# Tile 0's norm, router and gates moved ahead of the weight splits, and tile 6's packed block stored in two halves

**Profiler page.** One profiled execution on the slowest core, in us unless ns is written; L12 is line 12 of the kernel. 1 busy time (PEld: TensorE's weight loads), 2 busy tenths in 40 slices (PEclk: granted clock), 3 DMA queues, 4 the chain that ended last, 5 costly groups with the idle time before them and its releaser, 6 DMA issues.

```text
span 911.2 us, 11908 instructions
## 1 busy us (share of the span) xinstructions
PE 815.4 (89%) x3810; PEld 627.9 (69%) x3810; DVE 618.1 (68%) x1166; ACT 490.4 (54%) x768; POOL 481.7 (53%) x508
## 2 busy tenths in 40 slices
PE   5998797688858999899989999999999999999996
PEld 3776584576547767776777678767876886766664
DVE  2777975677357768776876687767767767677352
ACT  3877147042744466357535653574466447667553
POOL 0059696577523744983586345435644454266333
PEclk9998799589959999999999999999999999999999
DMA  3143606300302030003000400120020000000000
GB/s 127 47 115 96 184 2 178 111 12 1 82 0 82 1 82 1 1 0 93 1 1 2 116 0 2 27 66 0 0 69 23 0 0 12 1 0 13 1 12 12
DMA packets 37727, 35.81 MB, mean 39 GB/s; under 512 B 1584, under 2 KB 30512, under 8 KB 37680
## 3 DMA queue, kind: packets, MB, share of 16 engines
q1 hardware_dynamic: 37680, 35.22, 13.8%
HBM read 21.85 MB, written 13.37 MB: 39 GB/s over the span
## 4 chain that ended last, share of the span: by engine, by line
PE 56%; DVE 15%; issue 10%; POOL 10%; ACT 6%; DMA 2%; POOLq 0%; DVEq 0%; ACTq 0%; SPq 0%
PE bank L408 56%; POOL tpm L1105 2%; POOL tmp L1102 2%; POOL fbl L1161 2%; POOL acc L1169 2%; DVE sexp L1401 2%; DVE spread L1385 1%; DVE yg L1411 1%; DVE m L1446 1%; POOL fbl L1192 1%; ACT L1056 1%; DMA pack<-pk 1%; POOL fal L1200 1%; DVE fah L1631 1%; DMA ws<-in_wf 1%
## 5 line engine op out<-in xcount | busy, mean ns | idle before, releaser
L975 ACT ACTIVATE hf<-bank 128x512 f32<-128x512 f32 x64 | 38.3, 598 | 178.5 <-PE bank L408 171.1
L1161 POOL TENSOR_TENSOR fbl<-hf,fbh 128x512 fp32r<-128x512 f32 x64 | 81.9, 1280 | 91.1 <-DVE fbh L1574 91.1
L1102 POOL TENSOR_TENSOR tmp<-apm,tpm 128x31 f32<-128x31 f32 (+15 forms) x124 | 77.5, 625 | 52.8 <-DVE apm L1274 45.6
L1192 POOL TENSOR_TENSOR fbl<-hf,fbh 128x512 fp32r<-128x512 f32 x32 | 41.3, 1290 | 103.2 <-DVE fbh L1631 103.2
L408 PEld LDWEIGHTS bank<-pk,spread 128*128 128x128 f32 x640 | 82.3, 206 | 19.6 <-DVE spread L1385 13.8
L408 PE MATMUL bank<-pk,spread 128*128 128x64 f32 x640 | 85.0, 290 | 8.2 <-DVE spread L1385 7.3
L1572 DVE TENSOR_TENSOR fbl<-hf,fbh 128x512 fp32r<-128x512 f32 x64 | 59.5, 930 | 39.3 <-ACT fbh L979 39.2
L1105 POOL TENSOR_TENSOR tpm<-tpm,tmp 128x31 f32<-128x31 f32 (+15 forms) x124 | 77.9, 628 | 9.7
L1169 POOL TENSOR_TENSOR acc<-acc,yg 128x512 f32<-128x512 f32 x48 | 64.4, 1341 | 32.4 <-DVE yg L1411 32.4
L408 PE MATMUL bank<-fal,wfh 128*128 128x512 f32 x160 | 68.3, 427 | 2.7 <-ACT hf L1005 1.6
L1188 POOL TENSOR_TENSOR fal<-hf,fah 128x512 fp32r<-128x512 f32 x32 | 41.7, 1302 | 51.7 <-DVE fah L1626 51.7
(11 more groups left out here) (219 smaller groups left out, 2232.7 us busy)
## 6 DMA issues: line engine op xcount, KB each, us to landing
pack<-pk SPq DMA_DIRECT2D x7, 1280.0 KB, 6.8
pk<-pack SPq DMA_DIRECT2D x7, 1280.0 KB, 7.2
ws<-in_wf SPq DMA_DIRECT2D x11, 256.0 KB, 2.9
xs<-in_xh SPq DMA_DIRECT2D x8, 262.0 KB, 3.6
xt<-in_xh SPq DMA_DIRECT2D x8, 262.0 KB, 3.0
ws<-in_wm SPq DMA_DIRECT2D x8, 256.0 KB, 2.7
tt<-ttp SPq DMA_DIRECT2D x4, 512.0 KB, 2.8
out<-f SPq DMA_DIRECT2D x8, 256.0 KB, 2.5
```

The lines of the kernel that those rows point to most:

```text
L975: A.activation(hf[:, 0, :], bank[4][:, :], ACT.Gelu).then_inc(S["gelu_done"], 1)
L1102: G.tensor_tensor(m, a, r, ALU.mult).then_inc(S["t_mul"], 1)
L1161: G.tensor_tensor(fbl[:, s, :], hf[:, 1, :], f32(fbh[:, s, :]), ALU.subtract)\
L1192: G.tensor_tensor(fbl[:, o, :], hf[:, o % 2, :], f32(fbh[:, o, :]), ALU.subtract)\
```

**Timings so far.**

| | us |
|---|---|
| median of 3 runs (lowest, highest) | 915.89 (913.12, 917.56) |
| the profiled execution, its own time | 913.16 |
| its span | 911.2 |
| PE busy | 815.4 (89%) |
| DVE busy | 618.1 (68%) |
| ACT busy | 490.4 (54%) |
| POOL busy | 481.7 (53%) |

**Reference program.**

```python
x = layernorm(x + delta_rule_attention(x))   # q,k,v = silu(conv4(x @ W.T)); chunks of 32; 4 heads of 32
x = layernorm(x + moe(x))                    # top 2 of 8 experts, hidden 256, exact gelu; computed for all 8
x = layernorm(x + gated_linear_scan(x))      # y[t] = a[t] * y[t-1] + b[t]
x = layernorm(x + ternary_mlp(x))            # silu(g) * u, two 512x512 gelu layers, 512 -> 128

# the part of the first layer that is solved ahead for every chunk
attn = -(k_beta @ k.T) * tri_strict
for i in range(1, 32): attn[i] += attn[i] @ attn
# the router of the second layer
topv, topi = top_k(tokens @ router_w.T, 2);  w = softmax(topv)
for e in range(8): out += gate[:, e] * (gelu(tokens @ w1[e].T) @ w2[e].T)
```

**Change tried.** In `ramp2`, DVE first transposes the next pair's system (`solve_in(2)`) and splits two weight pieces, then does tile 0's head scale, tile 6's rows, `solve_out(1)`, tile 0's norm, top two and gates between the Gram rows, and only then splits the third piece and the next tile's input. PE computes tile 6's beta product already in `ramp1` and its third projection before tile 0's output product, in other banks, so that the first Gram product does not wait for them in the banks of before. The high parts of expert 0's hidden values go to the upper two slots of `fbh`, which now lies behind `fbl`; expert 0's high parts no longer overlap the packed block. Tiles 6 and 7 are stored as two halves of 640 KB, the first after the first eight chunks. `softplus_log`, about 24 operations on one column, moves from before `ramp1` into `ramp3`. SyncE's order in `ramp2` is as before: loads of pieces 15, 16 and 17 stand ahead of the store.

```diff
-        fbh = sb("fbh", [128, FC, W], F32R); fbl = sb("fbl", [128, FC, W], F32R)
+        fbl = sb("fbl", [128, FC, W], F32R); fbh = sb("fbh", [128, FC, W], F32R)
+        def low_slot(e):
+            return (e % 2) * HC
+        def high_slot(e):
+            return ((e + 1) % 2) * HC
+        def project_bank(t, m):
+            return m if t < LEAD else 0 if (t, m) == (LEAD + 1, 2) else 4 + m
+        def beta_bank(t):
+            return 3 if t < LEAD else 1 if t == LEAD + 1 else 7
...
             def store_pack(t):
-                need(sp, "gram_read", 2 * t + 2)
+                c0 = 0
                 need(sp, "kt_done", t + 1)
                 need(sp, "vt_done", t + 1)
+                if t > LEAD:
+                    need(sp, "gram_read", 2 * t + 1)
+                    need(sp, "pk_half", 16 * (t - LEAD - 1))
+                    c0 = 8
+                    sp.dma_start(io["pack"][:, t * CT:t * CT + c0, :, :], pks[t][:, 0:c0, 1:, :])\
+                        .then_inc(S["pk_half"], 16)
+                need(sp, "gram_read", 2 * t + 2)
                 need(sp, "pk_stored", 16 * (t - 1))
-                sp.dma_start(io["pack"][:, t * CT:(t + 1) * CT, :, :], pks[t][:, :, 1:, :]).then_inc(S["pk_stored"], 16)
+                sp.dma_start(io["pack"][:, t * CT + c0:(t + 1) * CT, :, :], pks[t][:, c0:, 1:, :])\
+                    .then_inc(S["pk_stored"], 16)
...
             # PE, ramp1 (end) and ramp2
                 project(s + 1, 0)
+                beta(s + 1)
                 project(s + 1, 1)
...
                 squares(s)
-                beta(s)
+                project(s, 2)
                 attention_out(a)
                 attention_var(a)
-                project(s, 2)
                 gram(s, 0)
                 router(a)
                 gram(s, 1)
                 gate_turn(a)
...
             # PE, dense
+                    if isinstance(m, int) and m == 0:
+                        pe.wait_ge(S["qkv_act"], 3 * (LEAD + 2))
+                        pe.wait_ge(S["bt_ready"], LEAD + 2)
                     delta_wu(a, 0)
                 if isinstance(m, int) and m in (0, 1):
                     pe.wait_ge(S["ws_lo"], WM // PIECE)
                     pe.wait_ge(S["rs_ln"], 2 * (LEAD + 2 + m))
-                    pe.wait_ge(S["gram_read"], 2 * (LEAD + 2 + m))
                 for e in range(E):
                     if m is not None:
                         up(m, e)
+                        if isinstance(m, int) and m in (0, 1) and e == 0:
+                            pe.wait_ge(S["gram_read"], 2 * (LEAD + 2 + m))
                         gate_rows(m, e)
...
             # ACT, ramp2
                 head_ln(a)
+                head_exp(a)
                 norms_ln(s)
-                head_exp(a)
                 norms_exp(s)
+                attention_square(a)
                 key_spread(s, 0)
-                attention_square(a)
                 rstd_ln("1", a, 2, a4)
                 rstd_exp("1", a, a4)
+                A.preload_act_table_set(SILU)
+                heads_in(s, 2)
                 key_spread(s, 1)
-                heads_in(s, 2)
-                beta_in(s)
                 gate_tanh(a)
...
             # ACT, dense
                         if e == 0 and isinstance(m, int) and m in (0, 1):
+                            act.wait_ge(S["gram_done"], 2 * (LEAD + 2 + m))
+                        if e == 1 and isinstance(m, int) and m in (0, 1):
                             act.wait_ge(S["pk_stored"], 16 * (LEAD + 1 + m))
...
             # POOL, ramp2
-                solve_init(2)
                 t_spread(a + 1, 0)
                 t_spread(a + 1, 1)
+                solve_init(2)
                 solve(2, range(10))
...
             # DVE
             solve_out(0)
-            softplus_log()
...
             def ramp2(a, s):
+                solve_in(2)
+                split_pieces(PIECES[s][:2])
                 head_scale(a)
                 unit_rows(s)
+                beta_rows(s)
+                solve_out(1)
                 attention_norm(a)
-                solve_out(1)
-                solve_in(2)
-                split_pieces(PIECES[s])
+                top_two(a)
+                value_rows(s)
+                gram_rows(s, 0)
+                gate_weights(a)
+                gram_rows(s, 1)
+                gate_rows(a)
+                split_pieces(PIECES[s][2:])
                 split_x(s + 1)
-                top_two(a)
-                gate_weights(a)
-                value_rows(s)
-                beta_rows(s)
-                gram_rows(s, 0)
-                gate_rows(a)
-                gram_rows(s, 1)

             def ramp3(m, a, s):
                 head_scale(a)
                 scale("2", m, m1, m3, x2).then_inc(S["x2"], 1)
+                softplus_log()
                 lru_input(m)
...
             # DVE, dense
+                        if e == 0 and isinstance(m, int) and m in (0, 1):
+                            dve.wait_ge(S["pk_half"], 16 * (m + 1))
+                        tt(fbl[:, sl, :], hf[:, 0, :], f32(fbh[:, sh, :]), ALU.subtract).then_inc(S["lo0"], 1)
```

More of the change, by code:

```diff
@@ L35 @@
 LEAD = 5
+SP_STEPS = 26
 SK, SQ, SV, SATT, SKT, SVT = range(6)
@@ L184, in low_of @@
             return part_of(p, wml, wfl)
-        names = """w_in cst_in conv_in x_in pk_stored pk_loaded tb_in fw_in ws_in0 ws_in1 ws_hi ws_lo xs_in tt_stored
+        names = """w_in cst_in conv_in x_in pk_half pk_stored pk_loaded tb_in fw_in ws_in0 ws_in1 ws_hi ws_lo xs_in tt_stored
             ws_sum ws_mean ws_cen s3_row s3_read cen_ready w3_scaled wo_sum wo_mean wo_cen
@@ L424, in beta @@
                     need(pe, "bt_ready", t)
-                    bk = 3
-                else:
+                elif t != LEAD + 1:
                     need(pe, "gram_read", 2 * t)
@@ L429, in beta @@
                         pe.wait_ge(*after("gb_ready", E))
-                    bk = 7
-                mm(by_seq(bank[bk][:, :]), wsm[:, 0, :], xs[:, :, HALO:HALO + TOK]).then_inc(S["beta_proj"], 1)
+                mm(by_seq(bank[beta_bank(t)][:, :]), wsm[:, 0, :], xs[:, :, HALO:HALO + TOK]).then_inc(S["beta_proj"], 1)
             def project(t, m):
@@ L445, in project @@
                         pe.wait_ge(*after("yg_ready", E))
-                o = m if t < LEAD else 4 + m
+                o = project_bank(t, m)
                 xh, xl = xsh[x_slot(t)], xsl[x_slot(t)]
@@ L464, in gram @@
                 need(pe, "gram_read", 2 * (t - 1) + g + 1)
-                if t >= LEAD:
+                if t >= LEAD and t != LEAD + 1:
                     pe.wait_ge(*((S["bt_ready"], t + 1) if g else (S["qkv_act"], 3 * t + 3)))
@@ L552, in down @@
                         pe.wait_ge(*after("lo1", E * t + e + 1))
-                    o, s = O_DN + (e * HC + c) * 128, (e % 2) * HC + c
-                    i = mm3(bank[6][:, :], wmh[:, o:o + 128], wml[:, o:o + 128], fbh[:, s, :], fbl[:, s, :],
+                    o, sh, sl = O_DN + (e * HC + c) * 128, high_slot(e) + c, low_slot(e) + c
+                    i = mm3(bank[6][:, :], wmh[:, o:o + 128], wml[:, o:o + 128], fbh[:, sh, :], fbl[:, sl, :],
                             start=c == 0, stop=c == HC - 1)
@@ L789, in heads_in @@
                 act.wait_ge(S["qkv_proj"], 3 * t + m + 1)
-                bk = bank[m if t < LEAD else 4 + m]
+                bk = bank[project_bank(t, m)]
                 if t == NT - 1 and m == 0:
@@ L809, in beta_in @@
                     act.wait_ge(*after("d2", 1))
-                A.activation(btanh[slot(t)], bank[3 if t < LEAD else 7][:, :], ACT.Tanh, scale=0.5).then_inc(S["bt_ready"], 1)
+                A.activation(btanh[slot(t)], bank[beta_bank(t)][:, :], ACT.Tanh, scale=0.5).then_inc(S["bt_ready"], 1)
             def norms_ln(t):
@@ L891, in lru_decay @@
             def lru_decay(m):
+                if isinstance(m, int) and m == 0:
+                    act.wait_ge(S["sp_step"], SP_STEPS)
                 act.wait_ge(S["lru_t"], 2 * m + 2)
@@ L918, in ramp1 @@
                 heads_in(s + 1, 0)
+                beta_in(s + 1)
             def ramp2(a, s):
@@ L969, in dense @@
                         k = E * m + e
-                        s = (e % 2) * HC
+                        s = high_slot(e)
                         act.wait_ge(S["up_done"], HC * k + 1)
@@ L1159, in dense @@
                         pool.wait_ge(S["hi1"], k + 1)
-                        s = (e % 2) * HC + 1
-                        G.tensor_tensor(fbl[:, s, :], hf[:, 1, :], f32(fbh[:, s, :]), ALU.subtract)\
+                        sh, sl = high_slot(e) + 1, low_slot(e) + 1
+                        G.tensor_tensor(fbl[:, sl, :], hf[:, 1, :], f32(fbh[:, sh, :]), ALU.subtract)\
                             .then_inc(S["lo1"], 1)
@@ L1568, in dense @@
                         k = E * m + e
-                        s = (e % 2) * HC
+                        sh, sl = high_slot(e), low_slot(e)
```

(6 more changed lines are left out.)

**Effect.** Change in run time: -1.0%.

| | before | after |
|---|---|---|
| median, us (lowest, highest; 5 runs each) | 915.75 (913.12, 917.56) | 906.52 (902.85, 907.52) |
| ratio, 95% interval | | 0.9895 (0.9872 to 0.9918) |
| the profiled execution, its own time | 913.16 | 902.85 |
| its span | 911.2 | 900.7 |

906.0 us was forecast. In a second comparison on another occasion the changed kernel took 905.42 us against 915.86 us, ratio 0.9891 (0.9854 to 0.9928).

What follows compares the result with a forecast made beforehand. The prediction took DVE's (VectorE's) order to set the pace where the change acts. It summed -13 (second expert earlier) + 3 (later norm) + 1 (store wait) - 1 (softplus) = -10 us, giving 906.0 us, range 901.0 to 911.0.

Steps and rivals of the forecast that it cites:

- VectorE's order sets the pace: Second ramp stage to second expert: DVE works almost without a gap from tile 0's norm at 153.4 us to 176.0.
- The second expert's first product 18 us after the norm instead of 31, 13 us less: First expert stage's start: delta product 15 us after the norm, second expert about 18 instead of 31; -13 us.
- The head scale now waits for two weight splits, and the norm comes 3 us later: Second ramp stage: two splits before head scale, their loads behind a block store; norm 1 to 4.5 us later, 3 taken.
- Piece 17's load holds the store back until some 12 us after the norm, for 1 us of waiting: SyncE's queue: store goes out some 12 us after the norm, lands at 20 as expert 1 wants it; perhaps 1 us.
- Moving softplus gives 1 us: Its steps held the first spread 6.5 us while TensorE was projecting: about 1 us gained; they fit DVE's third-stage idle time.
- The sum of 10 us comes by VectorE's order, and all of it reaches the end: Sum -13 + 3 + 1 - 1 = -10 us, all expected at the end since TensorE is 94% busy in what follows.

**Why the prediction's number was right and its main cause was not.**

906.0 us was forecast and 906.5 us measured, but the step that carried the sum does not hold as it was put: that VectorE's order sets the pace, so that what it saves arrives at the end. The main cause of the measured 9 to 10 us is the freed wait for the block store (other places for the experts' high parts and a store in two halves), together with the lists of TensorE, ScalarE and GpSimd and the moved softplus. In per cent of the old time, the places and halves alone gave 0.56 (interval 0.34 to 0.79), which is 5.1 us; the other engines' lists with softplus alone gave 0.44 (0.18 to 0.71), 4.0 us; both together, with VectorE's list still old, 1.11 (0.77 to 1.45), 10.2 us. The full change gave 1.05 and 1.09 on two occasions. Taking the places and halves out of the full change left 0.74 (0.45 to 1.03); this loss of 3 us is within the intervals. VectorE's order added nothing to the rest that these intervals, of about 3 us to each side, can show; where the store wait was still there it was worth some 0.3, from 0.44 to 0.74, which is within them too, though there the second expert did start 3.2 us earlier (39.5 instead of 42.7 us after tile 5's store). VectorE's order alone, on the kernel before, was not run, nor the full change without the other engines' lists.

Point by point:

- *The second expert's first product 18 us after the norm instead of 31, 13 us less.* The mechanism was right, the size a little off: 19.0 us (158.18 to 177.19) instead of 30.8, so 11.8 us less.
- *The head scale now waits for two weight splits, and the norm comes 3 us later.* Right: counted from tile 5's store, the norm came 17.1 us after it instead of 13.6, 3.5 us later. VectorE sat idle 5.9 us for a load that needed 7.5 us to land, issued right behind a store of 1,280 KB. With the two loads issued ahead of that store no load needed more than 4.2 us, the second expert's product came 3.3 us earlier (1.7 us by an earlier norm, the rest by the clock) and the kernel took 898.4 us instead of 905.4.
- *Piece 17's load holds the store back until some 12 us after the norm, for 1 us of waiting.* The store went out 13.1 us after the norm. VectorE waited 2.5 us for the first half, but TensorE had the next product to do, and none of it showed there.
- *Moving softplus gives 1 us.* Right: from the store of the first pair's solved matrices to tile 5's block store it was 36.0 us before, and 34.7 to 35.9 us in six executions of kernels with softplus moved, five of them between 34.7 and 35.2. With softplus in its old place and only the places changed it was 36.2 us.
- *The sum of 10 us comes by VectorE's order, and all of it reaches the end.* In the full change the second expert starts 8.4 us earlier (36.1 instead of 44.5 us after tile 5's store), and the rest of the first expert stage takes as long as before (44.3 and 44.5 us against 44.4), so this much did get through. What failed is the step that puts it down to VectorE's order. This order brings the second expert forward by 4.8 us (36.1 instead of 41.0 us after tile 5's store), yet the kernel with the old order took 905.6 us and the one with the new order 905.4.

  In the profiled executions the 4.8 us were given back in the two stretches behind: the rest of the first expert stage took 44.3 and 44.5 us instead of 41.1, the third ramp stage 43.7 and 43.8 instead of 42.6. TensorE issued the same work in both orders (205 and 206 matmul rows recorded in the first of them), and the granted clock tells the two apart.

  It was back at 1.00 at 40 us after tile 5's store with either order: with the new one TensorE ran the second expert's first 3.7 and 4.2 us still at 0.50, with the old one it began at 1.00. Before the clock rose TensorE had worked without a pause since its last wait, from 173.8 us on with the new order and from 171.7 with the old. Then, with the new order, the clock fell to 0.50 again for 3.4 us some 21 us into the stage, and once more for 3.4 us at the start of the third ramp stage; with the old order it did neither. By half the clock, an estimate, the 7.1 and 7.6 us at 0.50 in the expert stage cost up to 3.8 us, where 3.2 and 3.4 were measured, and the 3.4 us in the third ramp stage up to 1.7, where 1.1 and 1.2 were measured. The kernel before has all three of these pieces at 0.50 too, so between before and after they cancel.
- *What was left out.* The second expert stage was not in the sum at all. It, too, began with a wait for a store, that of tile 7: ScalarE stood 1.8 us for it, and TensorE only 0.2 us. With the places and halves back that stretch took 51.2 us, as in the kernel before; in all kernels that had them it took 46.9 to 49.7 us. So the new places give at least 1.5 us there, and up to 2.6 us more depend on the clock, by which two executions of the same kernel differ. But little of this reaches the end: behind that stage every kernel with the new places took 588.6 to 589.5 us, and every one without them 587.1 to 587.4, with TensorE busy 554.5 us or more for its 2554 recorded products instead of 551.8 or less. In the 184 to 186 us right behind that stage it spent 12 to 14 us at a clock of 0.50 instead of 3 to 5.

In the prediction's terms: VectorE's order was to bring most of the 10 us and, on top of the rest, brought nothing that can be seen; the other engines' lists with softplus, counted at 1 us, gave 4 us alone, and the freed store 5 us alone. That the sum still came out within 1 us is luck as far as its terms go.

What stays open: why the clock fell twice more with the new order and not with the old one. Two executions of the full change show it, and one of the kernel with VectorE's old order does not; one profile does not show that it must be so, though all four times of that kernel, 904.7 to 906.2 us, lie with those of the full change. Nor is it explained why the clock is lower for longer behind the second expert stage with the new places. Nor are the 4.0 us of the other engines' lists divided further: its profile shows 1.0 us by softplus and 1.8 us up to the second expert, of which the store's landing in 6.4 instead of 7.5 us, which may be chance, makes 1.1 us.

**What to carry to other kernels.**

Where a stage starts on the later of two things, a compute chain and a transfer, undo each alone before naming the cause: here the chain could be made 4.8 us longer at no cost, while the freed transfer alone was worth 5 us. Whether time saved ahead of a stage in which the matmul engine is over 85% busy was kept hung here on the granted clock behind: 8.4 us were kept where it stayed at 0.92, and 4.8 us were lost between kernels with 1.00 and 0.92. So the clock of the stages behind belongs in the comparison, not only the start of the first, and so does the time from the last stage looked at to the end. And a wait put at the head of an engine's list should be checked against what stands ahead of its load in the transfer queue: moving two loads of 256 KB ahead of one store of 1,280 KB, three lines of code, gave 7 us more, though only 1.7 us of this is the earlier norm and the rest came with the clock, in one profiled execution.

**What the runs showed of the hardware.**

The clock's level in a stage varies between executions of one kernel: the second expert stage of the changed kernel ran at 1.00 in one execution and at 0.92 in another, 46.9 and 49.5 us. In the one the clock was back at 1.00 2.3 us before the stage began, in the other 4.6 us after. The Trainium skill says in "TensorE: Matmul & The Clock Gate", section "Part 1: The HAM clock gate", that the number of matmuls run at the lower clock at a kernel's start differs from run to run of the same kernel; these two executions show the like for a stage in the middle.

A load of 256 KB landed in 2.7 us when it was issued alone and in 7.5 us directly behind a store of 1,280 KB. Removing that delay shortened the stretch up to the second expert by 3.3 us and the kernel by about 7 us: the rest of the first expert stage took 42.7 us at 0.96 instead of 44.5 us at 0.92, and the second expert stage 47.7 instead of 49.5. Here the clock gave more, where between the two orders of VectorE it had taken back.
